# Two graph and mixture-of-experts layers on one core: layer 0's expert tiles in float32 with weights per tile, and another order for each layer's first batch

### Which function is being tuned?

```python
def _layernorm(x, eps=1e-05): return (x - mean(x)) / sqrt(var(x) + eps)

def _L0_gnn_ref(x, adj, W_w, W_b, A, gate_w, gate_b):     # softmax attention is computed but not used
    h = einsum('bnf,of->bno', x, W_w) + W_b
    h_prime = leaky_relu(einsum('bij,bjf->bif', adj, h), 0.2)
    coeff = sigmoid(concat([x, h_prime]) @ gate_w.T + gate_b)
    return coeff * x + (1.0 - coeff) * h_prime

def _L0_ffn_ref(x, ...):                                  # E = 8, K = 2, H = 256
    xn = (x - mu) * rsqrt(var + 1e-5) * gamma + beta
    top_vals, top_idx = top_k(xn @ Wr + br, 2); w = softmax(top_vals)
    return sum over the two chosen e of w_e * (gelu(xn @ W1[e] + b1[e]) @ W2[e] + b2[e])

def _L1_gnn_ref(seq, adj, W, b, alpha):
    h = einsum('bnm,bmo->bno', adj, seq @ W.T + b)
    return where(h > 0, h, alpha * h)

def _L1_ffn_ref(x, ...):                                  # E = 8, top 2, H = 512, ln_g and ln_b per expert
    ...                                                   # as above, on softmax(xt @ Wr + br)

x = x + _L0_gnn_ref(_layernorm(x), adj, ...)
x = x + _L0_ffn_ref(_layernorm(x), ...)
x = x + _L1_gnn_ref(_layernorm(x), adj, ...)
x = x + _L1_ffn_ref(_layernorm(x), ...)
```

### Which lines change?

In layer 0's expert stage rows, hidden values and weights are float32: one matmul takes the place of three, the splits on VectorE go, gamma and beta are applied when the transposed rows are copied out of PSUM, and each tile's two weight matrices (128 KB each) are loaded from DRAM by the tile's owner into a ring of eight, issued one tile ahead of the rows. The start no longer loads, splits or uses the eight experts' weights, and x is loaded and normalised ahead of the parameters. In layer 0's graph stage the normalised rows go straight into the float32 table rows. In both layers the second half of batch 0 is combined, gated, normalised and ranked inside the pass over batch 1, and the other steps of that pass stand behind it. Layer 1 reads batch 2's results ahead of the wait for all tiles, and loads its exponential table ahead of the first use. Layer 1's expert arithmetic is as before.

```diff
+WRING = E
...
-ZL_ALL = 4
-NPREP = 18
+ZL_ALL = (3, 4)
+NPREP = 17
+
+
+def first_call(n):
+
+    return n + (n >= 3)
+
+
+def second_call(n):
+
+    return n + 3 + (n >= 1)
...
+        w1f, w2f = (m[:, 0:E * 2 * HID[0]].bitcast(f32).rearrange("p (e n) -> p e n", e=E) for m in wmem)
+        w1q, w2q = (m[:, 0:E * 2 * HID[1]].rearrange("p (e k n) -> p e k n", e=E, k=2) for m in wmem)
...
-            sp.dma_start(par[:, :], params).then_inc(s_par, 16)
...
+            def load_tile_weights(i, e):
+
+                if i >= WRING:
+                    sp.wait_ge(LY[0].yT_ps, i - WRING + 1)
+                for w, src in ((w1f, w1_0), (w2f, w2_0)):
+                    sp.dma_start(w[:, i % WRING, :], src[ds(e, 1), :, :]).then_inc(zr_in[i % ZRING], 16)
...
             def graph(l):
                 if l == 0:
                     load_x(0, 0)
+                    sp.dma_start(par[:, :], params).then_inc(s_par, 16)
                     load_x(0, 1)
-                    for e in range(E):
-                        load_weight(0, e, 0)
-                        load_weight(0, e, 1)
                     load_adj(0, 0)
                     load_x(0, 2)
                 else:
-                    tiles_back(0, NTILES)
                     load_results(2, 0)
                     load_results(2, 1)
+                    tiles_back(0, NTILES)
                 load_adj(l, 1)
...
+                    e = numbers(owner, 0, E - 1, mybir.EngineType.SP)
+                    for i in range(WRING):
+                        load_tile_weights(i, e[i])
...
+                    k = i + 1
+                    if l == 0 and WRING <= k < NTILES:
+                        if k % 8 == 0:
+                            e = numbers(owner, k, E - 1, mybir.EngineType.SP)
+                        load_tile_weights(k, e[k % 8])
...
             def ln2(l, n):
                 y = LY[l]
-                if n >= 1:
-                    act.wait_ge(y.zl, ZL_ALL * n)
-                normalise(y, 1, n, z, x3[n % 2])
+                if l == 1:
+                    if n >= 1:
+                        act.wait_ge(y.zl, ZL_ALL[l] * n)
+                    normalise(y, 1, n, z, x3[n % 2])
+                else:
+                    if n >= 2:
+                        act.wait_ge(y.scat[n % 2], sent(n - 2))
+                    normalise(y, 1, n, zrow[n % 2][:, :, 0, 0:D], x3[n % 2])
...
-                    weights_hi(0, 0)
-                    weights_hi(0, 1)
+                    act.wait_ge(s_prep, NPREP)
                     ln1(0, 1)
-                    weights_done(0, E)
                 else:
-                    weights_done(1, E // 2)
+                    weights_done(E // 2)
                     ln1(1, 1)
+                    fetch_table(ACT.Exp, 3)
                     act.wait_ge(LY[0].yT_ps, NTILES)
-                    weights_hi(1, 0)
+                    act.wait_ge(LY[1].w_in[0], 16 * E)
+                    for e in range(E // 2):
+                        weight_hi(e, 0)
+                        weight_hi(e, 1)
                 for b in range(NB):
                     if b >= 1 and l == 0:
                         gate_exp(b - 1)
...
                         t1_evac(l, b + 1)
                     if b >= 1:
                         ln2(l, b - 1)
-                        high_parts(l, b - 1)
+                        if l == 1:
+                            high_parts(l, b - 1)
+                    if b == 1:
+                        routing_exp(l, 0)
                     acc_evac(l, b, 1)
...
                 def gelu(i, e):
-                    k = i % 2
-                    if i >= 2:
+                    k, scale, b1 = i % 2, 1.0 / WSCALE if l else 1.0, b1tab[:, :] if l else col("b1_0")
+                    if l == 1 and i >= 2:
                         act.wait_ge(y.h16, i - 1)
+                    if l == 0 and i >= 4:
+                        act.wait_ge(y.yT_ps, i - 3)
                     for c in range(CH[l]):
                         if c % 2 == 0:
                             act.wait_ge(y.hps, CH[l] // 2 * i + c // 2 + 1)
-                        ins = act.activation(stage[l].h32[k][:, 256 * c:256 * c + 256],
+                        ins = act.activation(stage[l].h32[k if l else i % 4][:, 256 * c:256 * c + 256],
                                              hid_ps[k][c // 2][:, 256 * (c % 2):256 * (c % 2) + 256], ACT.Gelu,
-                                             bias=b1tab[l][:, ds(e * CH[l] + c, 1)], scale=1.0 / WSCALE)
+                                             bias=b1[:, ds(e * CH[l] + c, 1)], scale=scale)
...
                     go = lambda first, last: aggregate(l, b, first, last)
+                    if b == 1:
+                        hp_rows(l, 0, (1, 2))
                     go(0, 2)
-                    if b == 0 and l == 0:
-                        expert_biases(0, 0)
-                        expert_biases(0, 1)
                     if b == 1 and l == 1:
                         pe.wait_ge(LY[0].y_done, NTILES)
+                    if b >= 3:
+                        ranks(l, b - 2)
                     if b >= 2:
-                        ranks(l, b - 2)
-                    if b >= 1:
                         hp_rows(l, b - 1, (1, 2))
                     go(2, 9)
                     if b < NB - 1:
...
                     go(13, 15)
                     if b < NB - 1:
                         h_rows(l, b + 1, (2,))
-                    if b == 0 and l == 0:
-                        pe.wait_ge(y.b1_done, 1)
                     hp_rows(l, b, (0,))
+                    if b == 1:
+                        ranks(l, 0)
                     go(15, 16)
                 ranks(l, NB - 2)
...
-                    rows = zr[i % ZRING].bitcast(f16)
-                    for v in range(2):
+                    rows, zt = zr[i % ZRING], zt_ps[l][k]
+                    if l == 0:
                         for s in range(HALVES):
-                            ins = pe.transpose(zt_ps[k][:, (2 * v + s) * P:(2 * v + s + 1) * P],
-                                               rows[:, s, v * D:v * D + D], ident16[:, :])
+                            ins = pe.transpose(zt[:, s * P:s * P + P], rows[:, s, 0:D], ident)
+                    else:
+                        rows = rows.bitcast(f16)
+                        for v in range(2):
+                            for s in range(HALVES):
+                                ins = pe.transpose(zt[:, (2 * v + s) * P:(2 * v + s + 1) * P],
+                                                   rows[:, s, v * D:v * D + D], ident16[:, :])
                     ins.then_inc(y.zt_ready, 1)
...
                         o = hid_ps[k][c // 2][:, 256 * (c % 2):256 * (c % 2) + 256]
+                        if l == 0:
+                            ins = pe.matmul(o, w1f[:, i % WRING, c * P:c * P + P], zTe[k], start=True, stop=True)
+                            continue
                         for n, (w, v) in enumerate(((0, 0), (0, 1), (1, 0))):
-                            ins = pe.matmul(o, w1q[l][:, ds(e, 1), w, c * P:c * P + P],
+                            ins = pe.matmul(o, w1q[:, ds(e, 1), w, c * P:c * P + P],
                                             zTe[k][:, 256 * v:256 * v + 256], start=(n == 0), stop=(n == 2))
                         if c % 2 == 1:
                             ins.then_inc(y.hps, 1)
+                    if l == 0:
+                        ins.then_inc(y.hps, 1)
 
...
                 def down(i, e):
-                    pe.wait_ge(y.h16, i + 1)
+                    if l == 0:
+                        pe.wait_ge(y.gelu, i + 1)
+                    else:
+                        pe.wait_ge(y.h16, i + 1)
                     for c in range(CH[l]):
+                        if l == 0:
+                            ins = pe.matmul(yT_ps[:, 0:TILE], w2f[:, i % WRING, c * P:c * P + P],
+                                            stage[0].h32[i % 4][:, 256 * c:256 * c + 256],
+                                            start=(c == 0), stop=(c == CH[0] - 1))
...
-                    dve.wait_ge(y.zhi, b + 1)
-                    yield from zl.link(tt_(zrow16[j][:, :, 0, D:2 * D], z[:, :, :], zrow16[j][:, :, 0, 0:D], ALU.subtract))
-                    zl.put(V.tensor_copy(zrow16[j][:, :, 1, 0:2 * D], zrow16[j][:, :, 0, 0:2 * D]))
+                    if l == 0:
+                        dve.wait_ge(y.norm[1], b + 1)
+                    else:
+                        dve.wait_ge(y.zhi, b + 1)
+                        yield from zl.link(tt_(zrow16[j][:, :, 0, D:2 * D], z[:, :, :], zrow16[j][:, :, 0, 0:D], ALU.subtract))
+                    copied = zrow16[j] if l == 1 else zrow[j]
+                    part = 2 * D if l == 1 else D
+                    zl.put(V.tensor_copy(copied[:, :, 1, 0:part], copied[:, :, 0, 0:part]))
...
-                    write(first_norm(0, 0))
                     prepare_routers()
-                    write(first_norm(0, 1))
```

(88 more changed lines are left out.)

109 lines of the change are left out of this document (53 added, 56 removed).

### What does the profiler show before the change?

The page is one execution under the profiler, slowest core; times in us unless marked ns, Lnnn a source line. Parts: engine busy times, 40 slices in busy tenths (PEclk is TensorE's granted clock), DMA queues, the critical chain, the costliest instruction groups (busy, mean ns, idle before and its releaser), DMA issues.

```text
span 906.0 us, 17559 instructions
## 1 busy us (share of the span) xinstructions
PE 717.8 (79%) x4806; PEld 519.2 (57%) x4806; DVE 719.8 (79%) x2304; ACT 456.3 (50%) x1049; POOL 575.0 (63%) x544
## 2 busy tenths in 40 slices
PE   3988788882667778976888888885789999999940
PEld 3645444541455667855545545442568999899830
DVE  6577778788967758898678888777988999899884
ACT  4355555436435446554625445434655666666620
POOL 0006666657777777776502777767777877778871
PEclk9999999896879988997999999998899999999985
DMA  9576777724125577872398888734114554546637
GB/s 348 237 255 250 274 276 254 256 79 127 48 73 149 156 205 220 264 233 78 100 393 332 303 324 318 266 110 137 45 53 115 136 152 138 155 119 192 206 114 267
DMA packets 97899, 175.71 MB, mean 194 GB/s; under 512 B 14288, under 2 KB 60368, under 8 KB 97808
## 3 DMA queue, kind: packets, MB, share of 16 engines
q1 hardware_dynamic: 79376, 134.71, 44.5%
q0 software_dynamic: 17280, 35.69, 11.5%
q10 hardware_dynamic: 1152, 4.19, 1.2%
HBM read 122.30 MB, written 52.23 MB: 193 GB/s over the span
## 4 chain that ended last, share of the span: by engine, by line
POOL 35%; PE 25%; DVE 16%; issue 13%; DMA 5%; ACT 5%; SPq 0%; POOLq 0%; DVEq 0%; ACTq 0%
POOL yq L1360 27%; PE bank L686 15%; POOL zq L1349 8%; PE bank L670 3%; PE bank L699 3%; ACT n L473 2%; ACT dif L518 2%; DMA yq<-dif,zrb 2%; DVE zrow L1141 2%; DMA zrb<-zq 2%; PE bank L655 2%; DVE zrow L1142 1%; DMA zrow<-yq 1%; PE bank L798 1%; DVE adj L1300 1%
## 5 line engine op out<-in xcount | busy, mean ns | idle before, releaser
L1349 POOL DMA_INDIRECT zq<-zrow,idx x256 | 262.0, 1023 | 223.2 <-DVE idx L1086 145.8
L686 PE MATMUL bank<-adj,h 128*128 128x512 f32 x512 | 243.2, 616 | 1.1 <-DVE h L1019 1.1
L603 ACT ACTIVATE adj<-bank,b1tab 128x256 f32<-128x256 f32 x426 | 171.3, 474 | 129.9 <-PE bank L798 110.5
L1360 POOL DMA_INDIRECT yq<-adj,zrb x144 | 158.1, 1098 | 46.5 <-issue 42.7
L1360 POOL DMA_INDIRECT yq<-dif,zrb x140 | 154.8, 1106 | 42.7 <-issue 42.1
L798 PE MATMUL bank<-adj,w1mem 128*128 128x256 f16 x1278 | 171.3, 282 | 11.2 <-DVE adj L1283 11.2
L807 PE MATMUL bank<-adj,w2mem 128*128 128x256 f16 x1278 | 166.5, 276 | 1.2 <-DVE adj L1292 1.1
L686 PEld LDWEIGHTS bank<-adj,h 128*128 128x128 f32 x512 | 96.6, 200 | 94.8 <-issue 93.3
L1292 DVE TENSOR_TENSOR adj<-adj 128x512 f16<-128x512 f32 (+1 forms) x142 | 136.7, 963 | 4.9
L798 PEld LDWEIGHTS bank<-adj,w1mem 128*128 x1278 | 121.1, 101 | 29.1 <-issue 14.1
L807 PEld LDWEIGHTS bank<-adj,w2mem 128*128 x1278 | 126.2, 99 | 17.5 <-issue 2.6
(11 more groups left out here) (205 smaller groups left out, 809.4 us busy)
## 6 DMA issues: line engine op xcount, KB each, us to landing
adj<-in_adj_dram SPq DMA_DIRECT2D x60, 1024.0 KB, 9.6
zrb<-zq SPq DMA_DIRECT2D x142, 130.0 KB, 2.3
yin<-yq SPq DMA_DIRECT2D x18, 512.0 KB, 6.8
xs<-x SPq DMA_DIRECT2D x16, 512.0 KB, 5.4
xin<-xs SPq DMA_DIRECT2D x12, 512.0 KB, 7.7
adj<-yq SPq DMA_DIRECT2D x10, 512.0 KB, 5.8
xin<-in_x_dram SPq DMA_DIRECT2D x8, 512.0 KB, 6.8
zq<-zrow,idx POOLq DMA_INDIRECT x256, 2.8
```

The lines of the kernel that those rows point to most:

```text
L603: ins = act.activation(stage[l].h32[k][:, 256 * c:256 * c + 256], hid_ps[k][c // 2][:, 256 * (c % 2):256 * (c % 2) + 256], ACT.Gelu, bias= ...
L686: ins = pe.matmul(acc[hf][:, :], h[j][:, t, 0:D], adjs[(b + l) % 2][:, t, 512 * hf:512 * hf + 512], start=(t == 0), stop=(t == T - 1))
L1349: pool.indirect_dma_start(out=zq[l], out_offset=bass.IndirectOffsetOnAxis(ap=idx[b % 2][:, t, k:k + 1], axis=0), in_=zrow[b % 2][:, t, k, ...
L1360: pool.indirect_dma_start(out=yq[l], out_offset=bass.IndirectOffsetOnAxis(ap=zr[i % ZRING][:, s, D:D + 1].bitcast(u32), axis=0), in_=stage ...
```

### What were the times without the change?

| | |
|---|---|
| time, median of 3 runs | 908.12 us (904.89 to 1855.98) |
| the profiled execution, its own time | 907.76 us |
| its span in the profile | 906.0 us |
| busy: PE, PEld, DVE, ACT, POOL | 79%, 57%, 79%, 50%, 63% |
| DMA | 175.71 MB, mean 194 GB/s |
| chain that ended last, by engine | POOL 35%, PE 25%, DVE 16%, issue 13%, DMA 5%, ACT 5% |

### Faster or slower?

Change in run time: -0.63%.

The changed kernel took 900.35 us (median of 20 runs, 895.79 to 906.07), the kernel before 905.85 us in the same runs (908.12 in those known ahead). The ratio is 0.9937, with a 95% interval of 0.9919 to 0.9956: 0.6% faster, which is 5.7 us by the ratio and 5.5 by the medians. The forecast was 886 us.

A forecast was written before the change was run, and what follows sets the result against it. The prediction took GpSimd's indirect writes to bound layer 0's expert stage, with more on the path before it. Start 6, graph stage 7, expert stage 3 and hand-over 6 us came off 908, giving 886 us, range 871 to 904.

The forecast's parts named there:

- count of nothing for the new order: Both layers' first batch: early ranking of batch 0 starts GpSimd sooner, but it waits for later batches anyway; 0 us.
- The prediction's strongest way to the other side: Weight traffic lengthens landings, stalling GpSimd 15 us; first batch costs 5 us in each layer; about 911 us.
- Start and graph stage of layer 0, counted at 13 us: Before layer 0's expert stage: 6 us won at the start and 7 us over six batches of the graph stage.
- the start was counted at 6: Kernel start: 3.47 us of bias matmuls go, first normalisation no longer waits for parameters, about 3 us; 6 us won.
- counted at 7: Layer 0 graph stage: VectorE's 1.22 us subtraction and ScalarE's 1.06 us copy go from each batch; 7 us over six batches.
- Layer 0's expert stage, counted at 3 us shorter: Layer 0 expert stage: GpSimd's writes set it, removed VectorE and matmul work is off the path; 3 us of shorter waits.
- the float32 matmuls stay off the path: Layer 0 expert stage: GpSimd sets the time, so the changed matmul work does not.
- the 183 us which the prediction took for the floor: Layer 0 expert stage: GpSimd's 142 writes, 140.6 us, plus 0.30 us of issue after each, bound it at 183 us.
- The weight traffic was counted at 100 GB/s more: Layer 0 expert stage: 18.6 MB of tile weights add about 100 GB/s to 169 GB/s and still fit on average.
- Two thirds of the matmuls removed: Layer 0 expert stage: two thirds of the 256-column matmuls go, but this work is off the path.
- The hand-over, counted at 6 us: Layer 0 to layer 1: 5.27 us of reading batch 2's results and two adds no longer wait for the last tile; 6 us.

### Why the time fell by 5.7 us and not by 22

The main cause is the new order of each layer's first batch. With that order alone put back to the old one, float32 tiles and weights per tile kept, the kernel took 883.6 us: a ratio of 0.9729 to the kernel before, where the changed kernel has 0.9937. The order costs 18.9 us (good to about 4, an estimate from the intervals of the ratios), and 18.6 in a pair of kernels without most of the weight loads. The step of the prediction that failed is its count of nothing for the new order. Its range, 871 to 904, held the time, but a forecast of 22 us won met 5.7.

That the sum of everything else, 886 us, came within 2 us of the 883.6 is partly luck. Against the kernel before, the profiled execution with the old order won 18.6 us up to the first result write of layer 0 (13 had been counted), lost 1.2 in layer 0's expert stage (3 won had been counted), won 5.5 at the hand-over (6 counted) and 0.8 behind it. Two errors of opposite sign nearly cancel.

1. **The new order was counted as nothing.** The prediction said that GpSimd gets batch 0's rows sooner but waits for later batches anyway, so nothing is won. That GpSimd wins nothing held; that it gets the rows sooner held in layer 0 alone. Against the old order GpSimd's first table write came 1.3 us sooner in layer 0, where GpSimd then idled for 8.1 us in place of 1.5, and in layer 1 it came later, 47.2 us after the last result write in place of 41.3. Nothing won was then taken for nothing lost, and the price stood in the diff: in the pass over batch 1 VectorE runs one list in a row, where the old order interleaved its parts with each other and with steps that TensorE waits for. In layer 1, from batch 0's to batch 1's table rows, the step grew from 23.1 to 32.2 us and was 23.2 with the old order. In the 12 us behind batch 0's rows TensorE was busy for 3.86 us in place of 9.51 while VectorE was busy for 11.21 (11.60 with the old order). In layer 0 the same step, between the copies of the table rows, grew from 24.8 to 29.6 us (22.3 with the old order). With the old order in layer 1 alone the kernel took 890.3 us: by the ratios about 11 of the 19 us are layer 1's, and by the traces 10.6 us lie behind batch 0's rows there, between the means of three kernels each.

2. **The cause is the list, not one copy behind it.** Moving the copy that TensorE waited longest for (7.8 us) to right behind batch 0's rows, ahead of the rest of the list, left the time at 898.9 us and layer 1's step at 30.3 us: TensorE then waited 4.5 us for batch 3's normalised rows, whose VectorE steps are the last of that list. That the list costs, and not the moves on TensorE and ScalarE that came with it, is read from the chain of waits, which runs through VectorE alone for the 11.7 us from batch 0's rows to the end of that copy; it was not tested by itself. The Trainium skill, "Perfetto Trace Analysis", section "Tensor Engine Instruction (MATMUL, LD_WEIGHTS)", says that VectorE, ScalarE and GpSimd take their instructions strictly in order. The trace agrees: the copy started at 486.54 us, directly behind the last step of the list, 11 us after batch 0's rows.

3. **The prediction's strongest way to the other side named this cost, at 5 us a layer.** It was put beside a stall of 15 us by the weight loads, and given no part in the sum. Measured by the ratios were about 7.5 us in layer 0 and 11.4 in layer 1, each good to 6 or 7 us.

4. **Start and graph stage of layer 0, counted at 13 us.** The first result write came 13.6 us sooner (258.4 to 244.8), which looks like a hit and is not: with the old order it came 18.6 us sooner (239.8). The terms of that sum were too small by 5.6 us, and the new order ate 5.0. With the old order batch 0's table rows were copied 7.8 us sooner than before the change (the start was counted at 6), and the steps behind won another 10.8 up to the first result write (counted at 7).

5. **Layer 0's expert stage, counted at 3 us shorter.** It grew, from 186.1 to 192.1 us in the profiled execution (which took 5.7 us more than the median), and to 187.3 with the old order. That the float32 matmuls stay off the path was right: with weights loaded for eight tiles in place of 71, and all matmuls kept, the stage took 180.0 us, close to 137.9 us of writes and 142 x 0.30 us between them. It also means that the 183 us which the prediction took for the floor was none: the writes took 137.9 us in place of 140.6, for a cause that no run separates. The weight traffic was counted at 100 GB/s more and measured 78 (247 against 169), and that it fits was right: with the loads issued by ScalarE the stage took 182.0 us at 255 GB/s. What was not looked at is the queue that issues them. SyncE had waited 128 us of the stage for free slots of the ring, and after the change 22.6 us: the lead of the row loads was gone, and GpSimd waited 17.2 us for tiles in place of 4.1. Issuing the 116 weight loads of the stage took 47 us of that queue. The weight loads cost about 8 us of the kernel (0.9937 against 0.9844, good to about 5 us). The Trainium skill, "DMA: Bandwidth & Descriptors", section "Anatomy of one DMA — SWDGE (gpsimd) path", says that waits for semaphores take place on the issuing sequencer ahead of dispatch. The trace agrees: 12.2 us of waits for TensorE stand in SyncE's queue at the weight loads, ahead of the row loads that follow. How much of the 8 us is these waits and how much the issuing stays open.

6. **"Two thirds of the matmuls removed" was the wrong price.** One float32 matmul of 256 columns is two instructions. At the granted clock of 1.00 the chain has six float16 matmuls of before in 0.65 us and the four instructions that replace them in 0.86 us. From before and then from after:

```profile
308.14 0.65 PE bank L807 x6
```

```profile
255.77 0.86 PE bank L833 x4
```

   By these rows TensorE is busy a third longer with the weights, not two thirds less. The page after has 735.5 us of TensorE in place of 717.8. It cost nothing here only because GpSimd set the stage. The Trainium skill, "FP8 and Floating Point Precision", section "TensorE Precision Notes", counts four passes through the array for true float32. The trace agrees: 0.86 us / 4 is 215 ns for 256 columns in each of two instructions, twice the 108 ns (0.65 us / 6) of a float16 matmul, so four such passes for the pair.

7. **The hand-over, counted at 6 us.** From the last result write to batch 0's rows in layer 1 it was 41.5 us before and 36.0 with the old order: 5.5 us won. This step held, with some scatter: in the profiled execution of the changed kernel it is 38.5, and over all seven kernels with the new hand-over 35.5 to 38.5.

The strongest rival for the main cause, that GpSimd's queue sets the end of both graph stages and is helped by the early rows, would have left the kernel with the old order within 3 us of 900 or above; it took 883.6.

### What carries over to other kernels?

A step that brings work forward for one engine is paid on the engine that does it: before counting it as free, list what now stands ahead of the next thing that a busy engine waits for, and add up that list. An extra load has two prices, bytes and a place in its issuer's queue; look at how long that queue waits for free slots, because that waiting is the lead that the load will use up. And a first landmark that agrees with the forecast proves little while two terms of opposite sign lie ahead of it.

### What did the runs show of the hardware?

The same 16.5 MB of weight loads lengthened layer 0's expert stage by 7 to 12 us from SyncE's queue, which has to issue the rows as well (187.3 to 192.1 us in four kernels, against 180.0), and by 2 us from ScalarE's (182.0), although the DMA engines were busy for 0.82 of the time there, with more bytes per us than in the changed kernel (255 against 247 GB/s). One of these 128 KB loads took SyncE 0.35 to 0.38 us to issue (medians).

A float32 matmul of 256 columns is two instructions of 215 ns at the granted clock of 1.00, a float16 one is a single instruction of 108 ns.
